# Sums over expert groups and squares moved from GpSimd to VectorE, the second time mix moved one turn earlier, and a new order of work

**Profiler page.** How to read it: one execution, slowest core, us unless ns; L and a number is a source line. 1 busy time by engine, 2 the same in 40 slices (tenths; PEclk the granted TensorE clock), 3 DMA queues, 4 the chain that set the end, 5 groups by cost and what they waited for, 6 DMA issues and landing times. The chain is left out here.

```text
span 2369.4 us, 31292 instructions
## 1 busy us (share of the span) xinstructions
PE 2101.0 (89%) x9056; PEld 911.2 (38%) x9056; DVE 1613.9 (68%) x1892; ACT 1471.7 (62%) x1518; POOL 742.0 (31%) x589
## 2 busy tenths in 40 slices
PE   2659999998999989899898989989899998989897
PEld 1224334343443434343343434434343343434332
DVE  6384857869686785968678686776867678594532
ACT  1125756657665665766567576666666666575775
POOL 2113332232423323242332323224242322323233
PEclk9879999999999999999999999999999999999998
DMA  4012242523324232342423234242332424233342
GB/s 100 9 42 79 90 111 72 137 63 101 108 71 129 71 115 67 103 115 80 120 70 110 82 94 123 80 120 62 109 91 80 120 71 128 65 99 108 107 138 81
DMA packets 119719, 220.41 MB, mean 93 GB/s; under 512 B 34496, under 2 KB 64064, under 8 KB 119616
## 3 DMA queue, kind: packets, MB, share of 16 engines
q1 hardware_dynamic: 119616, 219.42, 32.4%
HBM read 164.79 MB, written 20.97 MB: 78 GB/s over the span
## 5 line engine op out<-in xcount | busy, mean ns | idle before, releaser
L594 ACT ACTIVATE g<-hp,b1t 128x1024 f32<-128x1024 f32 x1024 | 1086.6, 1115 | 530.8 <-PE hp L1155 433.3
L486 POOL TENSOR_TENSOR acc<-acc,cw 128x1024 f32<-128x1024 f32 x192 | 484.7, 2524 | 1084.8 <-DVE cw L997 1084.4
L1155 PE MATMUL hp<-ts,w1s 128*128 128x512 f32 x2048 | 753.3, 470 | 74.4 <-ACT g L594 69.9
L1175 PE MATMUL rp<-g,w 128*32 128x512 f32 x4096 | 534.9, 625 | 38.4 <-DVE acc L997 25.9
L1155 PEld LDWEIGHTS hp<-ts,w1s 128*128 128x128 f32 x2048 | 346.9, 191 | 553.2 <-ACT g L594 301.8
L997 DVE SCALAR_TENSOR_TENSOR cw<-rp,b2t,wbs 128x1024 f32<-128x1024 f32 x192 | 246.1, 1282 | 268.4 <-PE rp L1175 247.0
L475 POOL TENSOR_TENSOR c<-c 128x1024 f32<-128x1024 f32 x64 | 135.2, 2112 | 396.1 <-ACT c L567 395.9
L1063 PE MATMUL mp<-c,fwk 128*128 128x512 f32 x512 | 239.9, 601 | 6.5 <-ACT c L567 3.5
L1103 PE MATMUL mp<-c,fwv 128*128 128x512 f32 x512 | 233.6, 601 | 2.3 <-ACT AT L518 2.3
L1175 PEld LDWEIGHTS rp<-g,w 128*32 128x32 f32 x4096 | 100.9, 111 | 284.5 <-issue 210.3
L997 DVE SCALAR_TENSOR_TENSOR acc<-rp,b2t,wbs 128x1024 f32<-128x1024 f32 x64 | 81.8, 1279 | 95.0 <-PE rp L1175 86.8
(11 more groups left out here) (160 smaller groups left out, 2154.8 us busy)
## 6 DMA issues: line engine op xcount, KB each, us to landing
wbs<-wd SPq DMA_DIRECT2D x1024, 128.0 KB, 2.6
ts<-c SPq DMA_DIRECT2D x512, 64.0 KB, 2.0
xt<-in_L_attn_x SPq DMA_DIRECT2D x16, 512.0 KB, 4.7
c<-in_L_attn_x SPq DMA_DIRECT2D x16, 512.0 KB, 4.4
xps<-c SPq DMA_DIRECT2D x16, 512.0 KB, 3.0
xpf<-xps SPq DMA_DIRECT2D x16, 512.0 KB, 4.9
out<-comb SPq DMA_DIRECT2D x16, 512.0 KB, 3.2
wd<-c SPq DMA_DIRECT2D x16, 256.0 KB, 2.1
```

The lines of the kernel that those rows point to most:

```text
L486: pl.tensor_tensor(acc[:, q], acc[:, q], cw[:, j % TMP], ALU.add).then_inc(s["acc_ok"], 1)
L594: sc.activation(g[:, i % GS], hp[i % 2][:, :, :], ACT.Gelu, bias=b1t[:, e:e + 1]).then_inc(s["g_ok"], 1)
L1155: t = te.matmul(hp[i % 2][:, h, :], w1s[:, e, :], ts[:, 2 * q + h, :], start=True, stop=True)
L1175: t = te.matmul(rp[HD * j:HD * j + HD, i, :], w2[:, EG * gg + j, :], g[:, (EG * u + j) % GS, i, :], start=True, stop=True)
```

**Timings so far.**

| | before |
|---|---|
| median of 3 runs | 2374.61 us (2371.03 to 2374.86) |
| profiled execution, its own time | 2371.23 us |
| its span | 2369.4 us |
| TensorE matmul busy | 2101.0 us (89%) |
| VectorE busy | 1613.9 us (68%) |
| ScalarE busy | 1471.7 us (62%) |
| GpSimd busy | 742.0 us (31%) |
| mean granted TensorE clock | 0.967 |

**Computes.**

```python
def _L0_attn_ref(x, ...):                       # C = 256, hidden 1024
    x = x + lif(time_mix(layer_norm(x, ln1_s, ln1_b), ...))      # k, v, r projections, wkv scan, Wo
    x = x + lif(channel_mix(layer_norm(x, ln2_s, ln2_b), ...))
def channel_mix(x, tmk, tmr, Wk, Wr, Wv):
    xx = time_shift(x)
    xk = x * tmk + xx * (1.0 - tmk)             # the "second time mix"
    xr = x * tmr + xx * (1.0 - tmr)
    k = jnp.square(jax.nn.relu(xk @ Wk))        # the "squares"
    return jax.nn.sigmoid(xr @ Wr) * (k @ Wv)
def _L0_ffn_ref(x, Wm, bm, expert_emb, W1, b1, W2, b2, Wo, bo):   # 8 heads of 32, 16 experts, top 2
    h = x @ Wm + bm
    t = h.reshape(bs * L_ * H, HD)
    w = jax.nn.softmax(t @ expert_emb, axis=-1)
    topw, topi = jax.lax.top_k(w, K)
    hmid = jax.nn.gelu(jnp.einsum('td,edi->tei', t, W1) + b1, approximate=False)
    eo = jnp.einsum('tei,eio->teo', hmid, W2) + b2
    comb = (jnp.take_along_axis(eo, topi[:, :, None], axis=1) * topw[:, :, None]).sum(axis=1)
    return comb.reshape(bs, L_, d) @ Wo + bo
x = x + _layernorm(_L0_attn_ref(_layernorm(x), ...))
x = x + _layernorm(_L0_ffn_ref(_layernorm(x), ...))
```

**Modification.** The sums over expert groups (`a1` to `a15`) and the squares (`s0` to `s3`) leave GpSimd's program and stand in VectorE's with the same operands and semaphores; each sum comes after the weighting of its unit. The second time mix (`d2`, `mx2`) moves from the start of `channel` to the end of `mix`, behind `fl`; it is done in the turn that finds the flag, on the same engine. All five lists of labels are replaced, on all engines; of them only the start and the end of `MERGED` are shown.

```diff
-MIX = """... u u_ li ft sm1 fl""".split()
-CHANNEL = """d2 mx2 r2 r2_ rr f0 ...
+MIX = """... u u_ li ft sm1 fl d2 mx2""".split()
+CHANNEL = """r2 r2_ rr f0 ...
...
-MERGED = """l0 d2 l1 mx2 e0 e1 l2 l3 e2 q1 l4 e3 xl l5 cb1 out e4 z l6 e5 e6 r2 w0 r2_ l7 rr e7 l8 y0 y0_ f0 f0_ e8 g0 c0 l9
...
-l56 rb sp0 l57 e56 e57 c12 a10 y13 l58 e58 l59 a11 y13_ rc c13 l60 e59 w14 e60 a13 w15 l61 e61 y14 l62 rd l63 wT
-y14_ wc e62 ws sp1 u_ c14 e63 li a14 y15 y15_ c15 a15 ft fl""".split()
...
+MERGED = """w0 xl l0 e0 l1 e1 l2 q1 e2 cb1 l3 l4 out z e3 n5 l5 e4 st0 l6 e5 e6 r2 l7 r2_ e7 l8 l9 y0 rr y0_ f0 xb f0_ e8
...
+e55 w13 sp0 ra l56 y13 l57 e56 rb e57 y13_ u l58 l59 e58 c13 w14 l60 rc e59 y14 rd e60 l61 w15 a13 e61 y14_ c14
+l62 wT e62 wc l63 u_ e63 ws y15 a14 li y15_ c15 sp1 a15 ft fl d2 mx2""".split()
...
             def channel(m, first=False):          # GpSimd
-                for r in range(4):
-                    yield f"s{r}"
-                    pool.wait_ge(s["relu"], m * 4 + r + 1)
-                    pl.tensor_tensor(kk[r], kk[r], kk[r], ALU.mult).then_inc(s["sq"], 1)
+                yield from ()
             def experts(m):                       # GpSimd
-                for u in range(UNITS):
-                    q, gg = u // NG, u % NG
-                    if gg:
-                        j = 3 * q + gg - 1
-                        yield f"a{u}"
-                        pool.wait_ge(s["c_ok"], m * UNITS + u + 1)
-                        if gg > 1:
-                            pool.wait_ge(s["acc_ok"], m * ADDS + j)
-                        pl.tensor_tensor(acc[:, q], acc[:, q], cw[:, j % TMP], ALU.add).then_inc(s["acc_ok"], 1)
+                yield from ()
...
-            def channel(m, first=False):          # VectorE; what follows is now the end of mix(n)
-                q = Steps(dve, s["mix2"], m, MIX2)
+                q = Steps(dve, s["mix2"], n, MIX2)
                 yield "d2"
-                dve.wait_ge(s["c_t"], m * SHIFT + 3)
+                dve.wait_ge(s["c_t"], n * SHIFT + 3)
                 if not first:
-                    dve.wait_ge(s["wt_ps"], m)
+                    dve.wait_ge(s["wt_ps"], n)
                 ve.tensor_tensor(D2, cols(AT2), before(AT2), ALU.subtract).then_inc(s["d2"], 1)
                 yield "mx2"
-                dve.wait_ge(s["d2"], m + 1)
+                dve.wait_ge(s["d2"], n + 1)
                 if not first:
-                    dve.wait_ge(s["ts0_in"], m * HALF_TS)
-                    dve.wait_ge(s["ts1_in"], m * HALF_TS)
-                    dve.wait_ge(s["wd_out"], m * 16)
+                    dve.wait_ge(s["ts0_in"], n * HALF_TS)
+                    dve.wait_ge(s["ts1_in"], n * HALF_TS)
+                    dve.wait_ge(s["wd_out"], n * 16)
                 for dst, tm in ((XR2, FTMR), (XK2, FTMK)):
...
+            def channel(m, first=False):
+                for r in range(4):
+                    yield f"s{r}"
+                    dve.wait_ge(s["relu"], m * 4 + r + 1)
+                    ve.tensor_tensor(kk[r], kk[r], kk[r], ALU.mult).then_inc(s["sq"], 1)
                 yield "gt"
...
                     ve.scalar_tensor_tensor(cw[:, j % TMP] if gg else acc[:, q], rp[:, :, :], b2t[:, gg:gg + 1],
                                             wbs[:, i], ALU.add, ALU.mult).then_inc(s["c_ok"], 1)
+                    if gg:
+                        yield f"a{u}"
+                        dve.wait_ge(s["c_ok"], m * UNITS + u + 1)
+                        if gg > 1:
+                            dve.wait_ge(s["acc_ok"], m * ADDS + j)
+                        ve.tensor_tensor(acc[:, q], acc[:, q], cw[:, j % TMP], ALU.add).then_inc(s["acc_ok"], 1)
```

More of the change, by code:

```diff
@@ L33 @@
 HALF_TS = 16 * 16
-MIX = """xl st0 sm0 ap0 t1 at ct d1 mxk mxv mxr k k_ ke v v_ ve o dl ex r r_ re ex2 pq nm y u u_ li ft sm1 fl""".split()
-CHANNEL = """d2 mx2 r2 r2_ rr f0 f0_ g0 s0 f1 f1_ g1 s1 f2 f2_ g2 s2 f3 f3_ g3 s3 kv kv1 kv2 kv3 xf gt li2 ap3 ap4 ft2 fl2 xs t4 yt
+MIX = """xl st0 sm0 ap0 t1 at ct d1 mxk mxv mxr k k_ ke v v_ ve o dl ex r r_ re ex2 pq nm y u u_ li ft sm1 fl d2 mx2""".split()
+CHANNEL = """r2 r2_ rr f0 f0_ g0 s0 f1 f1_ g1 s1 f2 f2_ g2 s2 f3 f3_ g3 s3 kv kv1 kv2 kv3 xf gt li2 ap3 ap4 ft2 fl2 xs t4 yt
 pj pj_ th tl0 tl1 sp0 lg ra rb rc rd wT wc ws sp1""".split()
@@ L39 @@
 TAIL = "xb q1 cb1 out z n5 fz st".split()
-MERGED = """l0 d2 l1 mx2 e0 e1 l2 l3 e2 q1 l4 e3 xl l5 cb1 out e4 z l6 e5 e6 r2 w0 r2_ l7 rr e7 l8 y0 y0_ f0 f0_ e8 g0 c0 l9
-w1 y1 f1 e9 l10 s0 xb l11 f1_ e10 y1_ st0 e11 g1 l12 l13 f2 n5 e12 w2 f2_ e13 g2 c1 l14 l15 y2 sm0 e14 y2_ e15
-l16 ap0 c2 l17 t1 y3 a1 e16 at ct w3 e17 y3_ s1 l18 e18 w4 f3 a2 l19 f3_ e19 d1 l20 e20 c3 l21 y4 g3 mxk y4_ e21
-l22 w5 k mxv s2 l23 e22 c4 k_ w6 e23 ke mxr l24 e24 l25 y5 o y5_ e25 s3 kv l26 kv1 fz e26 l27 c5 kv2 l28 e27 l29
@@ L81 @@
-e56 l57 e57 y13 l58 e58 l59 e59 y13_ l60 l61 e60 w13 c13 e61 y14 a13 l62 e62 l63 w14 w15 y14_ e63 c14 y15 y15_
-c15 a14 a15""".split()
+MERGED = """w0 xl l0 e0 l1 e1 l2 q1 e2 cb1 l3 l4 out z e3 n5 l5 e4 st0 l6 e5 e6 r2 l7 r2_ e7 l8 l9 y0 rr y0_ f0 xb f0_ e8
+l10 g0 c0 y1 f1 e9 e10 l11 f1_ l12 y1_ g1 f2 w1 e11 e12 l13 e13 f2_ g2 l14 l15 c1 y2 e14 sm0 a1 w2 ap0 y2_ e15
+c2 t1 at w3 l16 l17 d1 y3 y3_ mxk fz a2 ct e16 c3 f3 e17 l18 s0 l19 e18 f3_ e19 l20 mxv a3 g3 l21 y4 y4_ k e20
+e21 l22 l23 e22 s1 k_ e23 s2 w4 c4 w5 l24 l25 ke e24 e25 y5 mxr y5_ o s3 kv l26 c5 dl kv1 e26 l27 kv2 l28 e27
@@ new lines @@
+kv3 l29 e28 a5 e29 l30 e30 y6 gt y6_ l31 e31 l32 w6 xf v e32 li2 l33 l34 c6 v_ ap3 e33 e34 w7 ap4 y7 ve y7_ r
+l35 l36 ex a6 e35 c7 e36 r_ l37 e37 w8 a7 l38 y8 re w9 e38 l39 y8_ l40 e39 pq c8 ft2 ex2 e40 y9 y9_ fl2 nm c9
+l41 w10 e41 l42 t4 e42 yt q0 l43 st l44 pj e43 e44 l45 y cb0 l46 w11 y10 e45 xs e46 l47 sm1 e47 y10_ l48 l49 a9
+e48 l50 e49 e50 l51 l52 c10 pj_ y11 e51 th tl0 a10 y11_ tl1 c11 e52 lg l53 l54 e53 y12 w12 y12_ e54 a11 l55 c12
+e55 w13 sp0 ra l56 y13 l57 e56 rb e57 y13_ u l58 l59 e58 c13 w14 l60 rc e59 y14 rd e60 l61 w15 a13 e61 y14_ c14
@@ new lines @@
+l62 wT e62 wc l63 u_ e63 ws y15 a14 li y15_ c15 sp1 a15 ft fl d2 mx2""".split()
+FIRST = """xl st0 sm0 ap0 t1 at ct d1 mxk mxv mxr pb0 k k_ ke v v_ ve o dl pb1 ex r r_ re ex2 pq nm y pb2 u u_ li ft sm1 fl
+d2 mx2""".split()
+FILL1 = """r2 xl st0 r2_ sm0 rr f0 f0_ g0 ap0 t1 at ct d1 f1 s0 f1_ g1 f2 f2_ s1 g2 f3 f3_ mxk s2 g3 mxv k k_ ke mxr o kv
+s3 kv1 kv2 kv3 dl gt v li2 xf v_ ve ex ap3 ft2 ap4 fl2 r r_ pq re t4 ex2 yt nm xs pj pj_ th tl0 tl1 lg ra rb rc
+sp0 rd wT wc y ws u u_ sp1 li ft fl d2 mx2 sm1""".split()
@@ new lines @@
+FILL2 = """w0 xl l0 e0 l1 e1 l2 l3 e2 l4 r2 e3 e4 l5 st0 e5 r2_ l6 sm0 l7 ap0 y0 rr y0_ f0 e6 l8 e7 l9 c0 f0_ e8 w1 e9 l10
+e10 l11 e11 g0 y1 l12 y1_ c1 a1 e12 l13 e13 f1 l14 f1_ l15 y2 g1 s0 y2_ e14 f2 l16 f2_ e15 e16 w2 l17 g2 c2 e17
+y3 t1 at a2 l18 s1 l19 y3_ w3 c3 ct f3 f3_ s2 e18 e19 w4 l20 a3 e20 y4 l21 g3 e21 y4_ d1 l22 mxk e22 k l23 mxv
+l24 e23 w5 k_ l25 e24 ke c4 y5 mxr e25 l26 e26 y5_ l27 l28 kv e27 l29 o w6 kv1 s3 kv2 c5 e28 e29 a5 l30 kv3 dl
+xf y6 l31 e30 e31 gt l32 y6_ li2 v e32 l33 c6 e33 ap3 l34 v_ e34 l35 y7 y7_ ve ex r a6 w7 e35 l36 r_ c7 l37 y8
@@ new lines @@
+e36 y8_ l38 re a7 pq e37 w8 l39 e38 l40 e39 c8 l41 w9 e40 ft2 l42 y9 y9_ ap4 e41 fl2 w10 ex2 t4 e42 l43 l44 c9
+e43 e44 yt q0 l45 pj e45 nm xs pj_ l46 th y e46 l47 cb0 tl0 y10 y10_ l48 a9 e47 tl1 l49 e48 e49 c10 l50 l51 a10
+e50 lg l52 e51 y11 y11_ l53 w11 e52 w12 l54 c11 u w13 y12 ra e53 rb y12_ a11 e54 c12 l55 l56 sp0 e55 rc y13 l57
+e56 l58 y13_ e57 l59 e58 e59 c13 l60 e60 rd sm1 l61 y14 w14 y14_ a13 e61 wT c14 w15 l62 l63 a14 wc ws e62 sp1 u_
+e63 y15 li y15_ c15 ft a15 fl d2 mx2""".split()
@@ new lines @@
+DRAIN1 = """w0 l0 e0 l1 l2 e1 q1 l3 e2 l4 cb1 out e3 z n5 r2 l5 e4 e5 l6 r2_ l7 e6 y0 y0_ e7 l8 rr c0 xb e8 l9 y1 l10 e9 e10
+f0 l11 l12 e11 w1 f0_ g0 fz y1_ e12 l13 f1 l14 e13 s0 e14 st l15 e15 c1 f1_ w2 a1 l16 y2 y2_ w3 g1 e16 f2 l17
+l18 c2 e17 e18 a2 f2_ l19 w4 l20 g2 e19 y3 y3_ c3 l21 e20 f3 e21 l22 e22 a3 l23 y4 y4_ l24 c4 e23 e24 l25 f3_
+e25 l26 g3 s1 y5 e26 y5_ l27 w5 kv s2 l28 e27 l29 e28 c5 a5 y6 y6_ l30 e29 e30 l31 kv1 w6 c6 a6 e31 w7 l32 kv2
+e32 l33 s3 e33 l34 y7 y7_ l35 e34 l36 e35 kv3 e36 c7 l37 w8 l38 y8 a7 e37 e38 y8_ w9 gt l39 xf e39 l40 l41 e40
@@ new lines @@
+li2 l42 e41 c8 e42 l43 y9 ap3 e43 w10 ap4 y9_ l44 e44 c9 ft2 l45 w11 e45 q0 l46 l47 cb0 fl2 y10 e46 t4 e47 yt
+l48 a9 l49 y10_ e48 pj pj_ th c10 xs e49 tl0 y11 y11_ l50 a10 e50 l51 tl1 e51 w12 c11 a11 lg l52 e52 l53 e53 sp0
+l54 l55 y12 ra w13 y12_ e54 e55 l56 l57 e56 rb c12 w14 e57 y13 rc l58 e58 l59 e59 y13_ l60 c13 l61 rd y14 e60
+l62 e61 l63 y14_ a13 e62 wT c14 a14 w15 e63 y15 y15_ wc c15 ws a15 sp1""".split()
+DRAIN2 = """w0 l0 l1 e0 e1 l2 e2 q1 w1 cb1 l3 e3 l4 e4 out z l5 l6 e5 e6 y0 l7 e7 l8 y0_ l9 c0 e8 l10 y1 w2 e9 l11 e10 y1_
@@ new lines @@
+l12 e11 e12 c1 l13 e13 y2 l14 w3 l15 y2_ a1 e14 l16 e15 l17 e16 c2 e17 y3 l18 a2 l19 y3_ e18 e19 l20 l21 e20 c3
```

(6 more changed lines are left out.)

**Effect.** Change in run time: +0.66%.

| | before | changed |
|---|---|---|
| median of 5 runs | 2374.86 us (2371.03 to 2375.6) | 2387.73 us (2383.47 to 2399.62) |
| ratio, 95% interval | | 1.0066 [1.0035, 1.0097] |
| span of the profiled execution | 2369.4 us | 2381.7 us |
| busy: TensorE, VectorE, ScalarE, GpSimd | 2101.0, 1613.9, 1471.7, 742.0 us | 2073.3, 1668.4, 1512.9, 164.6 us |

The change made the kernel slower by 13 us, 0.66%. GpSimd lost 577 us of work and VectorE gained only 54 us.

A forecast was written before the change was run, and what follows sets the result against it. The prediction took TensorE to bound the steady turns. From 2375 us it subtracted 22 us of TensorE's idle time (13 x 1.7) and 3 us in the fill, giving 2350 us, range 2305 to 2398.

The forecast's parts named there:

- The step that failed: In the fill: 3 us gained, since the next turn starts with the second time mix done.
- The second term of the sum: In the loop: 1.7 of TensorE's 10.6 idle us a turn gained, 13 x 1.7 = 22 us.
- VectorE's load a turn: On VectorE: 19.6 us a turn added to 101.5, 14 us given back, so it grows by only some 5 us.
- this part: On VectorE: the 6 time mix operations a turn give back up to 6 x (1189 - 613) = 3.5 us.
- The rival named: VectorE's in-order queue: sums and squares lengthen TensorE's waits by 2.7 us a turn, to 2410 us; chance of slower 0.27.

**Why the prediction was wrong.**

**The main cause.** The second time mix (VectorE's first work for the channel part, some 4 us) was moved to the end of the turn. There VectorE first waits 2.5 us for a DMA, then does the mix, then stands 6.2 us at its jump back to the start of the loop, and only then comes to the sum (`z`) that frees a PSUM tile for TensorE. TensorE stands 3.7 us a turn for it, and behind that wait its product ran at a granted clock of 0.53 and took 3.62 us where it had taken 1.92. With the mix put back at the start of the next turn, and all the rest of the change kept, the kernel took 2342 us, ratio 0.987 to the kernel before, where the whole change has 1.0066: the placement costs 46 us, and without it the change would have been a gain. In 12 turns of the loop, 42.3 us of that appear: 27.3 us of TensorE's idle time and 15.0 us of longer work. Put alone into the old kernel, the same placement cost 52 us (2425 us, ratio 1.0218).

**The step that failed.** The prediction gave the moved time mix 3 us of gain in the fill, "since the next turn starts with the second time mix done", and put its effect on the 13 turns of the loop at nothing, without a reason. It looked at what is ready when the turn starts, and not at what VectorE must pass before its next piece of work. No term of its sum takes up the jump, 3.2 us of "issue" ahead of the mix in the old trace. That gap was free before: behind it the mix and `z` were done at 1029.88 us, 2.0 us ahead of the product that needs the tile. The term had the wrong sign: the placement cost 46 us. In the fill no 3 us were gained either: the first `z` came 4.5 us later than before.

**The second term of the sum.** The prediction took 1.7 us a turn of TensorE's idle time as gained, 22 us in 13 turns. This did not come either, even where the mix was put back: in 12 turns TensorE idled 128.1 us there and 125.7 us in the kernel before. TensorE's waits for VectorE other than the one for `z` did fall, in the changed kernel from 31.9 us in six turns (11.5 + 10.3 + 7.3 + 2.8) to 15.3 (6.3 + 5.0 + 2.5 + 1.5), 2.8 us a turn, but its waits for ScalarE rose from 28.4 to 39.3 us, 1.8 us a turn, and the prediction had counted those for the gelu among the waits that can shrink, and had no term for their growth. The kernel with the mix put back is 31 us faster than the one before because TensorE's work is shorter, 1529.1 us against 1556.1 in 12 turns. Part of that is the granted clock, 0.974 against 0.967 as the mean of the runs; 0.7% of 1556 us is 11 us, an estimate. Where the rest lies is open. So even a measured time near 2350 us would have been luck in this term.

**What held.** VectorE's load a turn was to grow by only some 5 us, although 19.6 us of work were added. It grew by less, 1.65 us (101.77 to 103.42), since the operations that had run beside GpSimd returned to their lengths: the first normalisation from a mean of 1341 to 406 ns, the time mix from 1189 to 745 ns. The prediction took 613 ns for the latter, half of another operation's time; the row of the first turn has 748, so this part gives back 6 x 0.44 = 2.6 us and not 3.5. With the two operations back on GpSimd in the new order the two read 915 and 1692 ns. The Trainium skill, SBUF — State Buffer, section "SBUF: two separate sides", says that VectorE and GpSimd share one pair of ports as an exclusive lock: a VectorE operation that reads through both ports or has two inputs in SBUF, or a GpSimd operation, whichever starts first, keeps it for the whole instruction. By that rule a VectorE operation of 0.4 us beside a GpSimd one of 2.5 us waits for its end, and the trace of the kernel before agrees: a normalisation that began at 906.39 us took 2.44 us and ended at 908.83, just after the sum on GpSimd, which ended at 908.68.

```profile
906.23 2.45 POOL L486 TENSOR_TENSOR acc<-acc,cw 128x1024 f32<-128x1024 f32 x1 [0.63 <-DVE cw L997]
906.39 2.44 DVE L679 TENSOR_SCALAR s<-xt,mv_a,rs 128x256 f32<-128x256 f32 x1
```

**The rival named** was that sums and squares in VectorE's order would delay what TensorE waits for, by 2.7 us a turn, to 2410 us. In the old order this happens, and more: the move alone took 2446 us, ratio 1.0302, with TensorE's idle time up from 125.7 to 166.3 us in 12 turns, 3.4 us a turn, and its work 34 us longer at a granted clock of 0.96. In the new order it does not: there the move saves 33 us, the changed kernel against the one with the work back on GpSimd (ratios 1.0066 and 1.0204). The prediction priced the move without asking which order it met. The runs price the new lists too. With the work on VectorE and the mix at the start of the turn, the old lists gave 1.0302 and the new ones 0.987, 102 us less. With the work on GpSimd and the mix at the end, they gave 1.0218 and 1.0204, no difference. So the move and the order belong together. What in the new lists makes the difference was not taken apart, and the new lists with the work on GpSimd and the mix at the start were not run.

**Why the jump costs 6.2 us.** In the changed kernel it falls into a stretch in which the DMA engines are 85% busy with the token block, the residual and the experts' weights. With two of these loads held back the share is 47%, the jump costs 3.6 us, TensorE's wait for `z` is 7.6 us in six turns and not 22.3, and the kernel took 2340 us, ratio 0.9846, with the mix still at the end. So the loads lengthen the jump; by what path is not shown. The Trainium skill, Runtime: NRT & Kernel Launch, section "Instruction fetch mechanics", says that a taken branch to a target outside the two pages at hand forces a DMA fetch before execution goes on. By that rule a jump back over a long loop body waits for a transfer, and the traces agree as far as they can show it: the instruction queue has one packet in VectorE's gap, before and after. That VectorE waits for that packet was inferred from the run with fewer loads; no record ties the two. The two repairs work on the same wait of 3.7 us, and they were not tried together.

**What to carry to other kernels.**

A loop's jump can be a piece of work of some microseconds, here 3.1 to 8.3 us on VectorE, and longest where loads were in flight; the other engines' jumps were not measured. In an ordered queue, see what the engine must hand over next behind the jump, and put work that nobody waits for behind that. An idle time that says "issue" at a fixed place in each turn is a cost to be scheduled, and a move across it is not a plain shift. When work goes to another engine, judge it with the order it will have: the same move cost 72 us in one order and saved 33 us in another. And look at TensorE's idle time and its own work apart: of the 46 us of the placement about a third was work that got longer.

**What was not expected of the hardware.**

- VectorE's jump to the loop's start cost 3.2 us with the DMA engines 42% busy, 3.6 us at 47%, and 6.2 us at 85%. The share alone does not set it: with the mix put back it was 3.8 us at 38%, with the move alone in the old order 3.9 us at 42%, and with the work back on GpSimd 6.7 us at 90% and 7.0 us at 75% in two successive turns.
- The loads of SyncE, far ahead of their use, slowed a compute engine that uses none of them: holding two of them back was worth 52 us.
- A wait of TensorE can cost more than its length. Behind 3.65 us of waiting for `z` the granted clock was 0.53 for the next product, which took 3.62 us; behind 1.10 us of the same wait it took 1.92 us.
- Length of a turn and granted clock go together: with the mix put back, two successive turns lasted 137.0 us at a granted clock of 1.00 and 139.0 us at 0.98.

```profile
1019.65:1156.65 137.00, 125.97 (x568) 56.18 (x567) 103.54 (x134) 95.05 (x97) 9.67 (x18) 1.00 0.33 98
1156.65:1295.66 139.01, 128.84 (x568) 57.43 (x566) 103.62 (x134) 95.17 (x97) 9.68 (x18) 0.98 0.33 97
```
